# One decoder layer in a five-stage pipeline: setup work moved between engines, and the order of every engine written anew

## The chip, the cores and the metric

The kernel runs on one core of a Trainium2 chip. A core has TensorE (matrix products, transposes), VectorE, ScalarE, GpSimd and SyncE, which here only starts transfers. Each runs its own instructions in their written order, and they wait for each other on semaphores. The metric is the device time of one execution in microseconds (us); lower is better.

## The reference

32 sequences of 128 tokens with 256 channels, in float32, go through self attention, cross attention and a mixture of 8 experts, each behind a layer norm and each added to its input:

```python
x = x + _L0_attn_ref(_layernorm(x), Wq, bq, Wk, bk, Wv, bv, Wo, bo)
x = x + _L0_xattn_ref(_layernorm(x), ctx_1024, ctx_1024, ...)   # 16 heads, window of 64 tokens to each side
x = x + _L0_ffn_ref(_layernorm(x), router_w, expert_weights)    # top 2 of 8 experts
```

The self attention is an unusual one. The softmax runs over the queries (`axis=2`), the result for a key is its sum of weights times its own value, and heads are cut by a plain reshape:

```python
scores = jnp.einsum('neax,nebx->neab', Q, K)
A = jax.nn.softmax(scores, axis=2)
Out = jnp.einsum('neab,neax->neax', A, V)
```

The router takes a softmax over 8 logits and picks the two largest; the output is the sum of two experts' products, each with its probability added, weighted by the normalized two.

## The kernel before

Two sequences form a group, so there are 16 groups. Five stages work on five groups at once: PROJECT (norm 1 and q1, k1, v1), SELF (self attention, o1, norm 2), CROSS (k2, q2, v2, cross attention), ROUTE (o2, norm 3, router, first expert products) and EXPERTS (the last expert products, the output). Step i runs stage s on group i - s. There are 20 steps, 0 to 19: the first five and the last four are written out, 5 to 15 are a loop on the engine. Steps 4 to 15 run all five stages; they are called full passes here.

Every product is done in three parts, to keep float32's precision on rounded operands: an operand is split into a high part (rounded, by ScalarE: `high_...`) and a low part (what rounding left, by VectorE: `low_...`), and TensorE adds high x high, high x low and low x high. The weights are split once in the same way (`split_...`).

The names in an order: `turn_h1` transposes the normalized group through TensorE; `project_k1` and the like are products with weights, in two halves; `self_scores(u)` and `cross_scores(u)` (s0 to s7, c0 to c7) are scores of two heads; VectorE takes their maxima (`self_max`, `cross_max`), ScalarE their exponentials (`self_exps`, `cross_exps`, line 590); `self_weights(u)` sums by key; `cross_turn(u)` (t0 to t7) transposes cross weights, ScalarE and VectorE copy them in turn, `cross_attend(u)` (a0 to a7) multiplies by v2; `experts_half(h)` (e0 to e15) are halves of the products f0 to f7 (line 1430), which VectorE and ScalarE with GpSimd add up (`sum_first`; `scale_second` and `sum_second`).

SyncE copies the heads of q and k into operands that are zero elsewhere, with six small transfers each (`lay_k1`, line 365): four need the high part, the last two of k (or q) the low part. For that the operands must be cleared once: GpSimd does it with five memsets (line 529), and SyncE waits for the first four (`zeros_ready`) before its first lay. `spread_w` copies the sums of self weights to the token rows, where GpSimd multiplies them with v1 (`weigh_v`, line 537).

PSUM has seven banks for all this. The table `BANK_USERS` lists the users of the banks in the order of a step, with the stage and the bank; who takes a bank waits for the one ahead of it in the table to be read. The order of the work is set by this table and by a written list of calls for each engine at the end of its `iteration`.

Before step 0's products the weights must be loaded and split. Three come first (`split_first`); the other five and the router (`split_later`) and the experts' (line 610 and 867) come in step 0 behind q1. The biases by channel are scaled once (line 1102).

## Time and profile before

| | us |
|---|---|
| median of 3 runs (774.23 to 776.77) | 776.54 |
| the profiled execution | 776.02 |
| its span, first to last instruction | 774.2 |
| TensorE busy | 684.5 (88%) |
| VectorE busy | 639.4 (83%) |
| ScalarE busy | 594.8 (77%) |
| GpSimd busy | 209.6 (27%) |
| chain that ended last: TensorE, VectorE, issue, ScalarE | 57%, 18%, 8%, 7% of the span |

The span is what the trace covers; the execution takes 1.8 us more. Busy shares are means over the filling, the full passes and the draining. The chain that ended last is followed back from the last instruction, at each step to what released it.

### The profile page before, as it was taken

The numbers are of one execution on the slowest core, as the hardware profiler recorded it, in microseconds if no ns is written. First come the engines' busy times: TensorE is split into PE (matmuls) and PEld (weight loads), VectorE is DVE, ScalarE is ACT, GpSimd is POOL, SyncE is SP. The second block draws the span as 40 slices with busy tenths as digits, with TensorE's granted clock in tenths as the row PEclk, the third lists the DMA queues.
The fourth block names the chain that finished last, engine by engine and source line by source line (L and its number), as shares of the span: only waits on it lengthen the run. The fifth ranks groups of instructions, "written<-read, shape, count | busy, mean of one in ns | idle before, by whom it ended". The sixth has DMA issues, their size and how long they took to land.

```text
span 774.2 us, 21156 instructions
## 1 busy us (share of the span) xinstructions
PE 684.5 (88%) x5954; PEld 571.7 (74%) x5954; DVE 639.4 (83%) x2519; ACT 594.8 (77%) x2610; POOL 209.6 (27%) x296
## 2 busy tenths in 40 slices
PE   3167788999999999999999999999999999989777
PEld 3156676888878787878878787878888787867565
DVE  3736898888888998988888999988888889876743
ACT  3554888787888889787878888897878888884722
POOL 4412020231414131321414140422314141313133
PEclk9667999999999999999999999999999999999888
DMA  6604343233342333223242433322232423312000
GB/s 181 186 14 126 102 114 107 65 84 97 83 124 81 109 96 96 73 81 96 63 122 81 119 85 109 82 82 81 76 101 82 123 81 109 83 30 79 19 1 27
DMA packets 79337, 68.68 MB, mean 89 GB/s; under 512 B 12984, under 2 KB 79296, under 8 KB 79296
## 3 DMA queue, kind: packets, MB, share of 16 engines
q1 hardware_dynamic: 79296, 68.20, 31.6%
q8 instruction: 18, 0.29, 0.2%
q14 instruction: 23, 0.19, 0.1%
HBM read 13.38 MB, written 4.19 MB: 23 GB/s over the span
## 4 chain that ended last, share of the span: by engine, by line
PE 57%; DVE 18%; issue 8%; ACT 7%; SPq 5%; DMA 3%; POOL 2%; DVEq 0%; ACTq 0%; POOLq 0%
PE bank L1430 24%; PE bank L1302 7%; DVE bank L885 7%; PE bank L1290 7%; PE bank L1375 4%; PE bank L1280 4%; PE bank L1331 4%; PE bank L1391 4%; DVE nmax L885 3%; ACT space L590 3%; SPq L365 2%; PE small L1349 2%; ACT space L664 1%; SPq L419 1%; DVE v L1072 1%
## 5 line engine op out<-in xcount | busy, mean ns | idle before, releaser
L590 ACT ACTIVATE space<-bank,nmax 128x128 f32<-128x128 f32 x1024 | 362.3, 413 | 17.1 <-PE small L1349 8.0
L590 ACT ACTIVATION_READ_ACCUMULATOR space<-bank,nmax 128x1 f32 x1024 | 259.2, 254 | 0.0
L1430 PE MATMUL bank<-w_experts,turned_h 128*128 128x512 f32 x768 | 211.0, 410 | 1.3 <-ACT r_exp L681 1.0
L1430 PEld LDWEIGHTS bank<-w_experts,turned_h 128*128 128x128 f32 x768 | 138.7, 193 | 31.5 <-issue 7.1
L885 DVE CUSTOM_DVE_ANT_0 bank<-bank,mask 128x128 f32<-128x128 f32 x512 | 132.0, 321 | 8.3 <-PE bank L1363 5.9
L516 POOL TENSOR_TENSOR space<-space 128x256 f32<-128x256 f32 x128 | 94.9, 742 | 56.5 <-ACT space L664 44.8
L1375 PE MATMUL bank<-ident,space 128*128 128x128 f32 x512 | 80.6, 281 | 13.3 <-ACT space L590 7.2
L832 DVE TENSOR_REDUCE nmax<-bank 128x4 f32<-128x512 f32 x128 | 86.0, 673 | 3.0 <-PE bank L1331 3.0
L1375 PEld LDWEIGHTS bank<-ident,space 128*128 128x128 f32 x512 | 59.6, 143 | 27.4 <-issue 12.5
L909 DVE SCALAR_TENSOR_TENSOR space<-bank,r_c,space 128x256 f32<-128x256 f32 x128 | 61.3, 479 | 22.0 <-ACT space L674 12.2
L664 ACT ACTIVATE space<-bank,r_c 128x256 f32<-128x256 f32 x128 | 54.4, 484 | 22.6 <-PE bank L1430 22.6
L885 DVE DVE_READ_ACCUMULATOR2_ANT nmax<- 128x1 f32 x512 | 71.4, 139 | 0.0
L1363 PE MATMUL bank<-ks,qs 128*128 128x256 f32 x256 | 56.8, 318 | 15.5 <-DVE q_split L806 13.6
L1290 PE MATMUL bank<-turned_in,w_k 128*128 128x256 f32 x384 | 59.4, 301 | 10.0 <-DVE w_v L791 5.6
L1331 PE MATMUL bank<-qs,ks 128*128 128x256 f32 x256 | 49.3, 321 | 19.0 <-DMA qs<-q_split 17.2
L473 POOL TENSOR_TENSOR x_o<-x_in,brow 128x512 f32<-128x512 f32 x16 | 20.6, 1284 | 156.4 <-DVE stats L813 148.5
L1290 PEld LDWEIGHTS bank<-turned_in,w_k 128*128 128x128 f32 x384 | 51.9, 201 | 13.1 <-DVE w_v L791 6.0
L1302 PE MATMUL bank<-w_o,turned_o 128*128 128x256 f32 x384 | 57.8, 294 | 4.1 <-DVE turned_o L1022 2.5
L468 POOL TENSOR_SCALAR rstd<-moments 128x2 f32<-128x2 f32 x48 | 10.5, 218 | 184.4 <-DVE moments L819 184.4
L537 POOL TENSOR_TENSOR o<-v,w_tok 128x512 f32<-128x512 f32 x16 | 16.9, 1059 | 155.0 <-DMA w_tok<-w_row 155.0
L1302 PE MATMUL bank<-w_v,turned_in 128*128 128x256 f32 x384 | 58.6, 289 | 0.0
L1363 PEld LDWEIGHTS bank<-ks,qs 128*128 128x128 f32 x256 | 38.4, 195 | 25.3 <-DVE q_split L806 16.4
(116 smaller groups left out, 1257.5 us busy)
## 6 DMA issues: line engine op xcount, KB each, us to landing
qs<-q_split SPq DMA_DIRECT2D x192, 128.0 KB, 2.5
ks_in<-k_split SPq DMA_DIRECT2D x96, 128.0 KB, 2.4
ks<-k_split SPq DMA_DIRECT2D x96, 128.0 KB, 2.4
x_in<-in_x SPq DMA_DIRECT2D x16, 256.0 KB, 2.7
c_in<-in_ctx SPq DMA_DIRECT2D x16, 256.0 KB, 3.0
out<-space SPq DMA_DIRECT2D x16, 256.0 KB, 2.2
space<-in_L_ffn_expert_weights SPq DMA_DIRECT2D x3, 512.0 KB, 6.8
w_tok<-w_row SPq DMA_DIRECT2D x64, 4.0 KB
```

The lines of the kernel that those rows point to most:

```text
L516: nc.gpsimd.tensor_tensor(y[:, 1, :], y[:, 1, :], scaled[:, e % 4, :], ALU.add)\
L590: last = nc.scalar.activation(e[:, u % SLOTS, hh, b, :], scores[:, col:col + P], ACT.Exp, bias=nmax[:, u, hh * PAIR + b:hh * PAIR + b + 1] ...
L664: nc.scalar.activation(scaled[:, e % 4, :], bank[:, bank_of(f"f{2 * q + 1}"), (e % 2) * D:(e % 2 + 1) * D], ACT.Copy, scale=r_c[:, 1, e:e ...
L832: nc.vector.tensor_reduce(nmax[:, u, :], scores.rearrange("p (s a) -> p s a", a=P), AX.X, ALU.max, negate=True).then_inc(maxed, 1)
L885: last = nc.vector.tensor_tensor_reduce(block, block, mask[:], 1.0, MASKED, ALU.add, ALU.min, nmax2[:, u, s:s + 1])
L909: nc.vector.scalar_tensor_tensor(out=y[:, 0, :], in0=bank[:, bank_of(f"f{2 * q}"), (e % 2) * D:(e % 2 + 1) * D], scalar=r_c[:, 0, e:e + 1] ...
L1290: last = nc.tensor.matmul(bank[:, bank_of(name), m * TOK2:(m + 1) * TOK2], weights[:, wp, c, m * P:(m + 1) * P], turned[:, xp, c, :], star ...
L1302: last = nc.tensor.matmul(bank[:, bank_of(name), b * D:(b + 1) * D], turned[:, xp, c, b * TOK:(b + 1) * TOK], weights[:, wp, b, c, :] if l ...
L1331: last = nc.tensor.matmul(bank[:, bank_of(f"s{u}"), hh * TOK2:(hh + 1) * TOK2], ks1[:, e, :], qs1[:, :, :, t:t + 8], start=True, stop=True)
L1363: last = nc.tensor.matmul(bank[:, bank_of(f"c{u}"), hh * TOK2:(hh + 1) * TOK2], qs2[:, e, :], ks2[:, :, e, :], start=True, stop=True)
L1375: last = nc.tensor.transpose(bank[:, bank_of(f"t{u}"), col:col + P], e2[:, u % SLOTS, hh, b, :], ident[:])
L1430: last = nc.tensor.matmul(bank[:, bank_of(f"f{f}"), :], turned_h3[:, xp, c, b * TOK:(b + 1) * TOK], WE[:, wp, c, col:col + 2 * D], start=( ...
```

## The change

It comes with these words: GpSimd clears the operands behind the first deviation; first low parts in front of the bias scaling; experts' weights split in the second pass. What the code does: three pieces of setup move. GpSimd's clearing of the operands goes from the end of step 0's list to the place right behind the deviations, and its clearing of v2 to step 1. The scaling of the biases is cut out of `normalize1` and stands ahead of it, and `split_first` stands behind `normalize1`, ahead of h1's low part. The experts' weights are cut out of `split_later` into `split_experts`, which runs in step 1 (`i == SELF`); `split_later` itself now stands ahead of k1's and q1's parts. Beside that the lists of all engines but GpSimd's are in a new order for every step, and the table of banks with them (two of its lines are shown).

```diff
 BANK_USERS = [
-    ("c5", CROSS, 4), ("t1", CROSS, 0), ("attended", CROSS, 1), ("t2", CROSS, 6), ("turn_o1", SELF, 0),
-    ("c6", CROSS, 5), ("t3", CROSS, 2), ("c7", CROSS, 6), ("t4", CROSS, 3), ("f0", ROUTE, 2), ("o1", SELF, 0),
+    ("c4", CROSS, 0), ("c5", CROSS, 4), ("attended", CROSS, 1), ("t2", CROSS, 6), ("c6", CROSS, 5),
+    ("t3", CROSS, 3), ("c7", CROSS, 6), ("f0", ROUTE, 2), ("turn_o1", SELF, 0), ("t4", CROSS, 3),
...
 # SyncE
                 lay_q2()
+                load_context()
                 spread_w()
+                lay_k1()
+                lay_q1()
                 store()
-                lay_k1()
-                load_context()
-                lay_q1()
                 load_x()
 # GpSimd
                 def clear_v2():
-                    if isinstance(i, int) and i == PROJECT:
+                    if isinstance(i, int) and i == SELF:
                         pool.wait_ge(w_low, 8 + 2 * C)
...
                 deviation3()
+                clear_operands()
                 sum_second()
                 residual2()
                 weigh_v()
+                clear_v2()
                 residual1()
                 deviation2()
-                clear_operands()
-                clear_v2()
 # ScalarE
                         split_high(names[FIRST_WEIGHTS:])
+
+                def split_experts():
+
+                    if isinstance(i, int) and i == SELF:
                         act.wait_ge(experts_in, 2 * C * 16)
                         for k in range(2 * C):
                             nc.scalar.activation(e_half(0, k), e_raw[k], ACT.Copy).then_inc(w_high, 1)
...
                 self_exps(0)
+                self_exps(1)
                 high_k2()
-                self_exps(1)
...
                 high_h1()
+                split_later()
                 self_exps(6)
                 router_exps()
                 self_exps(7)
                 high_k1()
-                high_q1()
-                split_later()
                 cross_exps(0)
                 cross_exps(1)
+                high_q1()
+                split_experts()
                 copy_turned(0)
...
 # VectorE
+                def split_experts():
+
+                    if isinstance(i, int) and i == SELF:
                         dve.wait_ge(falling_ready, EX)
...
                         normalize(0, gp, x_in)
+
+                def scale_biases():
                     if isinstance(i, int) and i == PROJECT:
...
                 low_k2()
+                self_max(5)
+                scale_biases()
                 sum_first(2)
                 low_q2()
-                self_max(5)
                 normalize3()
                 normalize1()
                 self_max(6)
+                split_first()
...
-                self_invert(5)
-                split_first()
-                cross_max(0)
                 self_invert(6)
                 route_share()
+                cross_max(0)
+                cross_max(1)
                 self_invert(7)
+                split_later()
                 route_top(0)
-                cross_max(1)
-                route_equal(0)
                 low_k1()
-                route_key(0)
                 copy_w_row()
                 cross_max(2)
+                route_equal(0)
                 cross_max(3)
                 low_q1()
+                route_key(0)
+                copy_turned(1)
+                split_experts()
                 cross_max(4)
+                cross_max(5)
+                add_v1()
...
 # TensorE
                 experts_half(13)
+                project_v2(0)
+                self_scores(6)
+                turn_h3()
                 experts_half(14)
                 experts_half(15)
-                turn_h3()
                 project_v2(1)
                 turn_h1()
+                self_scores(7)
...
                 project_q1(0)
-                project_q1(1)
+                cross_scores(2)
                 self_weights(5)
                 self_weights(6)
                 self_weights(7)
-                cross_scores(2)
+                project_q1(1)
+                cross_turn(0)
                 cross_scores(3)
                 project_v1(0)
-                cross_turn(0)
+                cross_turn(1)
                 cross_scores(4)
                 cross_scores(5)
-                cross_turn(1)
+                cross_attend(0)
+                cross_attend(1)
+                cross_turn(2)
                 project_v1(1)
...
```

ScalarE in step 0: `k_split` and `q_split` are the high parts of k1 and q1, `w_o` to `w_o` the later weights.

```order
 L563 ACTIVATE w_v<-space 128x512
 L572 ACTIVATE turned_in<-bank 128x512
-L581 ACTIVATE k_split<-bank,bcol 128x2x128 x2
-L581 ACTIVATE q_split<-bank,bcol 128x2x128 x2
 L563 ACTIVATE w_o<-space 128x512
 L563 ACTIVATE w_q<-space 128x256 x2
```

```order
 L563 ACTIVATE w_o<-h 128x512
 L563 ACTIVATE w_o<-x 128x512
-L610 ACTIVATE w_experts<-space 128x1024 x3
-L610 ACTIVATE w_experts<-v 128x1024
+L581 ACTIVATE k_split<-bank,bcol 128x2x128 x2
+L581 ACTIVATE q_split<-bank,bcol 128x2x128 x2
 L590 ACTIVATE space,sum<-bank,nmax 128x128 x24
```

The parts of k1 and q1 moved behind the later weights, and the experts' weights are gone from step 0.

VectorE at the start of step 0, before: `h` is the normalized group, `bcol` the scaled biases, `w_q` to `w_v` the first low parts, `turned_in` the low part of turned h1.

```order
L813 BN_STATS stats<-x_in 128x6 x2
L819 BN_AGGR moments<-stats 128x2 x2
L826 TENSOR_SCALAR h<-x_in,moments,rstd 128x256 x2
L1102 TENSOR_SCALAR bcol<-bcol_raw 128x2 x4
L798 TENSOR_TENSOR turned_in<-bank,turned_in 128x512
L791 SCALAR_TENSOR_TENSOR w_q<-space,w_q 128x256 x2
L791 SCALAR_TENSOR_TENSOR w_k<-space,w_k 128x256 x2
L791 SCALAR_TENSOR_TENSOR w_v<-space,w_v 128x512
```

The same place now:

```order
L818 BN_STATS stats<-x_in 128x6 x2
L824 BN_AGGR moments<-stats 128x2 x2
L1113 TENSOR_SCALAR bcol<-bcol_raw 128x2 x4
L831 TENSOR_SCALAR h<-x_in,moments,rstd 128x256 x2
L796 SCALAR_TENSOR_TENSOR w_q<-space,w_q 128x256 x2
L796 SCALAR_TENSOR_TENSOR w_k<-space,w_k 128x256 x2
L796 SCALAR_TENSOR_TENSOR w_v<-space,w_v 128x512
L803 TENSOR_TENSOR turned_in<-bank,turned_in 128x512
```

The scaling moved ahead of the normalizing, and the turned group's low part behind the weights' low parts.

TensorE in step 3, from c2 on (the full passes have the same order), before: `ks,qs` are cross scores (c2, c3, then c4, c5), `ident,space` the turns t0 and t1, `w_v` the first half of v1. In brackets stands what a row waits for; `emptied_q1` is q1's low part, which frees q1's bank.

```order
L1363 MATMUL bank<-ks,qs 128x256 [waits self_exped]
L1363 MATMUL bank<-ks,qs 128x256
L1363 MATMUL bank<-ks,qs 128x256 [waits emptied_v2]
L1363 MATMUL bank<-ks,qs 128x256
L1302 MATMUL bank<-w_v,turned_in 128x256 [waits r_exped,emptied_turn_h1]
L1302 MATMUL bank<-w_v,turned_in 128x256 x5
L1375 MATMUL bank<-ident,space 128x128 [waits cross_exped]
L1375 MATMUL bank<-ident,space 128x128 x3
L1363 MATMUL bank<-ks,qs 128x256 [waits emptied_k1]
L1363 MATMUL bank<-ks,qs 128x256
L1363 MATMUL bank<-ks,qs 128x256 [waits emptied_q1]
```

Now, from q1's second half on (c2 stands ahead of it): t0, c3, v1's first half, t1, c4.

```order
L1303 MATMUL bank<-turned_in,w_q 128x256 [waits emptied_turn_h1]
L1303 MATMUL bank<-turned_in,w_q 128x256 x5
L1388 MATMUL bank<-ident,space 128x128 [waits r_exped,cross_exped]
L1388 MATMUL bank<-ident,space 128x128 x3
L1376 MATMUL bank<-ks,qs 128x256 [waits self_exped]
L1376 MATMUL bank<-ks,qs 128x256
L1315 MATMUL bank<-w_v,turned_in 128x256 [waits cross_exped,emptied_turn_h1]
L1315 MATMUL bank<-w_v,turned_in 128x256 x5
L1388 MATMUL bank<-ident,space 128x128 [waits cross_exped]
L1388 MATMUL bank<-ident,space 128x128 x3
L1376 MATMUL bank<-ks,qs 128x256 [waits emptied_q1]
```

The row that waits for q1's low part was c5, behind c4; it is c4 now, behind t1.

## Rows read from the trace of the kernel before

**Rows 1.** Busy time of each engine, its instructions, TensorE's clock: the full passes.

```profile
144.40:660.40 516.00, 494.74 (x4468) 417.10 (x4464) 465.74 (x1872) 435.14 (x1945) 146.94 (x204) 1.00 0.33 92
```

**Rows 2.** TensorE in time, one pass: start, us, line, count [idle before, releaser].

```profile
298.04 0.63 PE L1375 MATMUL bank<-ident,space 128*128 128x128 f32 x4 [0.29 <-ACT space L590]
...
299.87 0.50 PE L1363 MATMUL bank<-ks,qs 128*128 128x256 f32 x2 [0.97 <-DVE q_split L806]
300.21 0.60 PE L1375 MATMUL bank<-ident,space 128*128 128x128 f32 x4
300.56 0.96 PE L1302 MATMUL bank<-w_v,turned_in 128*128 128x256 f32 x6
...
304.01 0.63 PE L1375 MATMUL bank<-ident,space 128*128 128x128 f32 x4 [0.51 <-DVE v L842]
```

**Rows 3.** All engines in time, the start.

```profile
5.99 0.73 DVE L826 TENSOR_SCALAR h<-x_in,moments,rstd 128x256 f32<-128x256 f32 x2 [1.25 <-POOL rstd L470]
...
9.81 0.38 DVE L1102 TENSOR_SCALAR bcol<-bcol_raw 128x2 f32<-128x2 f32 x4 [3.08 <-DMA bcol_raw<-in_L_xattn_bk]
...
13.82 1.27 POOL L473 TENSOR_TENSOR x_o<-x_in,brow 128x512 f32<-128x512 f32 x1 [7.87 <-DMA brow<-in_L_xattn_bo]
...
15.04 1.80 POOL L529 MEMSET ks_in<- 128x2048 f32 x1
...
19.46 0.63 ACT L563 ACTIVATE w_o<-space 128x512 fp32r<-128x512 f32 x1 [0.53 <-DMA x_o<-in_L_xattn_Wv]
...
21.98 3.51 POOL L529 MEMSET ks<- 128x4096 f32 x1
...
23.20 0.62 ACT L563 ACTIVATE w_o<-x 128x512 fp32r<-128x512 f32 x1
...
25.34 0.17 DVE L860 TENSOR_TENSOR router_t<-small,router_t 128x16 fp32r<-128x16 f32 x1
...
25.61 3.82 SPq L365 DMA_DIRECT2D ks_in<-k_split  x6
...
35.23 2.07 PE L1331 MATMUL bank<-qs,ks 128*128 128x256 f32 x8 [15.26 <-DMA qs<-q_split]
```

**Rows 4.** VectorE, GpSimd and ScalarE in the same pass; r_hot's durations in ns.

```profile
293.03 0.17 DVE L931 RECIPROCAL r_rsum<-r_sum 128x2 f32<-128x2 f32 x1 [0.67 <-ACT r_exp L681]
...
297.95 0.33 DVE L885 CUSTOM_DVE_ANT_0 bank<-bank,mask 128x128 f32<-128x128 f32 x1
...
298.94 0.87 DVE L806 SCALAR_TENSOR_TENSOR q_split<-bank,bcol,q_split 128x256 fp32r<-128x256 f32 x2
...
301.45 0.77 DVE L968 TENSOR_TENSOR r_hot<-falling,r_first 128x16 f32<-128x16 f32 x1
...
301.13 1.06 POOL L537 TENSOR_TENSOR o<-v,w_tok 128x512 f32<-128x512 f32 x1 [8.19 <-DMA w_tok<-w_row]
...
295.66 0.84 ACT L581 ACTIVATE q_split<-bank,bcol 128x256 fp32r<-128x256 f32 x2 [0.54 <-PE bank L1290]
...
299.12 0.65 ACT L650 ACTIVATE space<-bank 128x512 f32<-128x512 f32 x1
...
L968 DVE TENSOR_TENSOR r_hot<-falling,r_first x32: 163/172/795, 129.2 to 758.2; 128x16 f32<-128x16 f32 x32
```

**Rows 5.** VectorE in time: the experts' weights (step 0), and step 1.

```profile
26.64 3.50 DVE L867 TENSOR_TENSOR w_experts<-space,w_experts 128x1024 fp32r<-128x1024 f32 x3 [1.12 <-ACT w_experts L610]
...
57.89 0.69 DVE L842 TENSOR_TENSOR v<-bank,brow 128x512 f32<-128x512 f32 x1 [4.42 <-POOL o L537]
59.62 0.69 DVE L798 TENSOR_TENSOR turned_o<-bank,turned_o 128x512 fp32r<-128x512 f32 x1 [1.04 <-ACT turned_o L572]
```

**Rows 6.** The drain: ScalarE, TensorE, and a stretch as in rows 1.

```profile
715.50 0.60 ACT L572 ACTIVATE turned_h<-bank 128x512 fp32r<-128x512 f32 x1 [3.09 <-PE bank L1280]
...
755.79 13.64 PE L1430 MATMUL bank<-w_experts,turned_h 128*128 128x512 f32 x48 [1.00 <-ACT r_exp L681]
...
755.79:761.00 5.21, 5.21 (x13) 4.15 (x14) 3.57 (x23) 0.91 (x2) 0.00 (x0) 0.53 0.02 8
```

More of the change, by code:

```diff
@@ L42 @@
     ("turn_h2", CROSS, 3), ("k2", CROSS, 1), ("o2", ROUTE, 2), ("q2", CROSS, 3), ("s4", SELF, 4),
[L43 to L50 removed]
+    ("f4", EXPERTS, 5), ("s5", SELF, 2), ("f5", EXPERTS, 0), ("f6", EXPERTS, 1), ("v2", CROSS, 5),
+    ("s6", SELF, 3), ("turn_h3", ROUTE, 4), ("f7", EXPERTS, 2), ("turn_h1", PROJECT, 0), ("s7", SELF, 6),
+    ("logits", ROUTE, 4), ("k1", PROJECT, 1), ("c0", CROSS, 2), ("c1", CROSS, 5), ("q1", PROJECT, 0),
+    ("c2", CROSS, 6), ("t0", CROSS, 4), ("c3", CROSS, 3), ("v1", PROJECT, 2), ("t1", CROSS, 5),
+    ("c4", CROSS, 0), ("c5", CROSS, 4), ("attended", CROSS, 1), ("t2", CROSS, 6), ("c6", CROSS, 5),
+    ("t3", CROSS, 3), ("c7", CROSS, 6), ("f0", ROUTE, 2), ("turn_o1", SELF, 0), ("t4", CROSS, 3),
+    ("t5", CROSS, 4), ("o1", SELF, 0), ("f1", ROUTE, 5), ("t6", CROSS, 0), ("f2", ROUTE, 3), ("t7", CROSS, 6),
+    ("f3", ROUTE, 4), ("turn_r", CROSS, 6),
 ]
@@ L768, in iteration @@
                 cross_exps(4)
+                cross_exps(5)
                 high_o1()
-                cross_exps(5)
                 cross_exps(6)
+                copy_turned(4)
                 cross_exps(7)
-                copy_turned(4)
+                copy_turned(6)
                 base()
                 spread_r()
-                copy_turned(6)
                 scale_second(0)
@@ L1186, in iteration @@
                 low_o2()
+                self_max(1)
                 low_h2()
-                self_max(1)
                 statistics1()
@@ L1250, in iteration @@
                 route_invert()
-                add_x1()
                 route_weights()
-                copy_turned(5)
+                statistics_x1()
                 route_spread()
                 route_sum()
-                statistics_x1()
+                aggregate_x1()
                 route_done()
                 invert_r()
-                aggregate_x1()
+                copy_turned(7)
                 sum_first(0)
-                copy_turned(7)
+                normalize2()
                 sum_first(1)
-                normalize2()
                 divide_o2()
@@ L1514, in iteration @@
                 project_q2(0)
+                self_scores(4)
                 project_q2(1)
-                self_scores(4)
+                experts_half(8)
                 self_scores(5)
-                experts_half(8)
                 experts_half(9)
@@ L1546, in iteration @@
                 self_weights(7)
-                cross_scores(2)
+                project_q1(1)
+                cross_turn(0)
                 cross_scores(3)
                 project_v1(0)
-                cross_turn(0)
+                cross_turn(1)
                 cross_scores(4)
                 cross_scores(5)
-                cross_turn(1)
+                cross_attend(0)
+                cross_attend(1)
+                cross_turn(2)
                 project_v1(1)
-                cross_attend(0)
-                cross_turn(2)
-                turn_o1()
-                cross_scores(6)
-                turn_router()
-                cross_attend(1)
-                cross_turn(3)
-                cross_attend(2)
-                cross_scores(7)
+                cross_scores(6)
+                cross_turn(3)
+                cross_scores(7)
+                cross_attend(2)
+                experts_half(0)
+                turn_router()
+                turn_o1()
+                experts_half(1)
                 cross_turn(4)
-                experts_half(0)
                 cross_attend(3)
+                cross_turn(5)
                 project_out1(0)
-                experts_half(1)
-                cross_turn(5)
                 project_out1(1)
-                cross_turn(6)
                 experts_half(2)
                 experts_half(3)
-                experts_half(4)
                 cross_attend(4)
                 cross_attend(5)
+                cross_turn(6)
+                experts_half(4)
+                cross_turn(7)
                 experts_half(5)
-                cross_turn(7)
                 experts_half(6)
```

34 lines of the change are left out of this document (12 added, 22 removed).

## Prediction

> **What bounds the kernel now.** I read the busy times by stage first, then one pass of the loop in order of time, then both ends. Of the span of 774.2 us, 516.0 (from 144.4 to 660.4) are twelve full passes, steps 4 to 15, 43.0 each [rows 1]. TensorE is busy in them for 494.7 at a granted clock of 1.00; VectorE for 465.7, ScalarE for 435.1. So in the loop TensorE sets the time, and only what it waits for can be won. In the pass from 273.5 to 316.5 it waits three times [rows 2]: 0.29 for an exponential ahead of t0, 0.97 for VectorE's low part of q1 ahead of c5, 0.51 for the value bias ahead of t3. That is 1.77, and 43.0 - 1.77 = 41.2 is its work, which agrees with 494.7/12. The first 144.4 us fill the pipeline and the last 113.8 drain it; there single chains bind. The first of them [rows 3] goes from the bias loads to GpSimd's x_o at 13.82, over its memsets to 25.5, to SyncE's lay of k1 at 25.61, and TensorE starts the first scores at 35.23.
>
> **The start (step 0).** GpSimd's five memsets no longer stand behind x_o, which waited for the biases until 13.82, but directly behind the first deviation, which VectorE uses at 5.99 [rows 3]. The four that SyncE waits for took from 15.04 to 25.49 = 10.45 us, so they are over at about 16.4. Taken alone that frees the lay of k1 nine microseconds earlier. But ScalarE now rounds the five later weights ahead of k1's high part: these landed at 19.46, and their rounding ends at 23.82 [rows 3]. A high part in two halves takes 0.84 [rows 4], so k1's is ready at 24.7, where SyncE's lay started at 25.61 before: 0.9 is won, not nine. SyncE needs the low part of k1 only for the last two of six copies; VectorE splits the later weights first (to 25.5, as before) and has that low part, 0.87 like q1's, at 26.4, while four copies at 3.82/6 = 0.64 last until 27.2. So nothing is added there, and the first scores start at about 34.3.
>
> The words of the change (first low parts in front of the bias scaling) and VectorE's order do not agree: the low parts stand behind the scaling, and the first normalizing now stands behind it too. The scaling waited for its load until 9.81, so normalizing moves from 5.99 to 10.2. The turn, its two parts and k1's products follow it, and end at about 17. ScalarE's wait for the later weights hides this, since it reads k1's bank at 23.8 at the earliest. Without that cover k1's high part would start some 0.8 later than its old 16.6.
>
> **The experts' weights (step 1).** On VectorE they cost 3.50/3 = 1.17 each, 4.6 in all [rows 5], on ScalarE 1.0 each just ahead; before, both lay in step 0's wait for the copies. In step 1 they now stand behind q1's parts and ahead of v1's bias and o1's low part. VectorE was idle there for 4.42 and 1.04 us [rows 5]. In the new order q1's second half comes behind the self weights, so q1's low part ends 0.7 later, at about 54.2, the split at 59.0, and o1's low part, two operations of 0.6 later, at 60.2; it ended at 60.31. So the split costs nothing, and the 0.9 of step 0 is kept. Its bounds are 0 and +1.0: the row of self weights is copied about 1.0 earlier in the new order, and o1 could have had that. I take 0, the idle rows. GpSimd's clearing of v2 now waits for this split until 59; behind it stand x_o and the second deviation, and both need the statistics behind o1, so nothing is late.
>
> **The loop.** From the pass's first row to the router's products TensorE's old and new rows hold the same work, only in another order, and no wait of it is in either. So the router starts at the same time. VectorE's stretch from the router's reciprocal (293.03) to the end of low q1 (299.81) is full [rows 4]. The new stretch has the same operations except the router's key (0.17), which moves behind, so low q1 ends at 299.6. TensorE waited for it ahead of c5; in the new order it waits ahead of c4, which now takes q1's bank. On the way it has done t1 (0.35) in place of c4 (0.34 like c5), and it has not waited the 0.29 for t0, since ScalarE now runs the first two cross exponentials ahead of q1's high part. So it arrives at 299.87 - 0.97 - 0.29 = 298.6 and goes on at 299.66, a wait of 1.05, and is 0.21 ahead of the old order. The 0.51 for the value bias goes, since v1's bank is now taken by f0, which comes later than t3 did. Behind c4 I followed each bank and each producer. The closest is o1's low part: From 299.6 VectorE has four cross maxima of 1.0 (297.95 to 298.94), four operations of 0.6 and three of 0.1, 6.7 in all, and 0.2 of wait for v1: 306.5. TensorE wants it after the sixteen pieces from c4 to t5, whose spacings in this pass add up to 7.1: 306.8. So a pass wins 0.21 + 0.51 = 0.72, and twelve win 8.6. The bounds are 1.77 x 12 = 21 won, and a loss of the size of the second rival; I take what the working gives.
>
> One row of VectorE bears on this. The router's r_hot took 0.77 where GpSimd's product with v1 ran from 301.13 to 302.19, and the median of its 32 rows is 0.172 [rows 4]; it ended as GpSimd did. In the new order it comes about 3 us later, with GpSimd idle, and I count 0.17. If it took 0.77 there as well, o1's low part would be at 307.1, 0.3 late for TensorE: +3.6 in all, 767.9. The Trainium skill, in "SBUF — State Buffer", section "Who interferes with whom", says that a VectorE operation with two SBUF inputs and a GpSimd operation that reads SBUF exclude each other; by that rule the 0.6 goes with the neighbour, and the trace's row agrees with it.
>
> SyncE lays k1 and q1 ahead of the store of the output, and loads the context first. The lays come some 2 us earlier, the store some 7 later. It still lands about 2 us ahead of the next base that waits for it, so I count zero; if it were late, the base and the first expert sums would be, which is a part of the first rival.
>
> **Steps 2 and 3** have the same order without the experts. There a wait for q2's copies binds ahead of the cross scores; k2's high part is about 1 us later, but the last copies go by its low part, which is not. I take half a pass's gain: 2 x 0.35 = -0.7 (bounds 0 and -1.6).
>
> **The drain.** The turn of h3 now stands ahead of the last expert products, so ScalarE's rounding of it, at 715.50 after a wait for that turn [rows 6], can start once these products end: 0.3 earlier, and 0.2 in the next step: -0.5. In the last step but one f0 no longer takes the router's bank, so the 1.00 us of TensorE's wait for the router's exponential at 755.79 goes: -1.0. The 48 products behind it took 13.64 us; in the first 5.21 of these the granted clock was 0.53 [rows 6], so nearly all at the level of 1.2 GHz. I keep that fall of the clock. Without it 5.2 x (1 - 0.53) = 2.4 more would be won: 761.9. The Trainium skill, in "TensorE: Matmul & The Clock Gate", Part 1, says that half speed is the default and that activity lifts it; by that the missing wait could keep the clock up, but the router's small products stay ahead of it and the trace does not show which of the two lowered it. I give it one in four.
>
> **Sum.** -8.6 (loop) - 0.9 (start) - 0.7 (steps 2, 3) - 0.5 - 1.0 (drain) = -11.7: the span goes from 774.2 to 762.5. The profiled execution took 776.02, 1.8 more than its span, and lies 0.07% under the median of 776.54, so I forecast 764.3.
>
> **Rivals.** First, the loop keeps its 43.0, because a new wait of 0.7 stands where I took something for ready: 764.3 + 8.6 = 772.9. For it: VectorE has only (516.0 - 465.7)/12 = 4.2 us of slack in a pass. Against it: behind c4 nothing that I followed comes closer than 0.2.
>
> Second, slower. ScalarE's high part of q1 now stands behind two cross exponentials, which took the 2.6 us from 296.5 to 299.12 [rows 4]. It ended at 296.5, 0.54 of it after a wait, and now ends at 296.5 + 2.6 - 0.54 = 298.6; VectorE comes to the low part at 299.6 - 0.87 = 298.7. Only 0.1 us lies between. For each microsecond that ScalarE is late there, TensorE waits one longer ahead of c4, in all twelve passes. From 0.8 late on the loop loses; at 1.4 late it has lost 0.6 x 12 = 7.2 over the old one: 764.3 + 8.6 + 7.2 = 780.1. For it: the second exponential hangs on VectorE's second cross maximum. Against it: ScalarE was idle for 0.54 ahead of q1's high part and no longer is.
>
> Third, more is won: half of the wait for q1's low part goes too, and the new order has fewer switches between kinds of products. 1.5 a pass: 764.3 - 0.78 x 12 = 755.
>
> Fourth, the start does not do what it says, since the later weights bind it alone and land later than 19.46: +0.9, 765.2. This moves the sum and not its sign.
>
> **Chances.** The forecast (760 to 769, with the clock and r_hot in it) 0.55, the loop unchanged (771 to 775.5) 0.14, slower 0.15, more won 0.12, the rest 0.04. About 0.3%, 2.3 us, can be told from no change here, so faster means under 774.2. Faster: 0.55 + 0.12 + some 0.08 of the unchanged loop = 0.75; same 0.08; slower 0.17. From half of the third rival to the end of the first the range is 755.5 to 776; the forecast's own is 760 to 769.
>
> **What would show it.** Right: passes of 42.3; one wait of about 1.0 for q1's low part ahead of the cross scores, and none for the value bias; SyncE's first lay at 24.7, released by ScalarE's k1 and not by GpSimd; the first scores at 34.3; no wait ahead of the last 48 products. Wrong: passes of 43.0 or more, with a wait of TensorE for o1's low part, or of VectorE for ScalarE's q1; or o1's low part of step 1 later than 59.4.

## The result, and the profile after

The changed kernel takes 765.7 us (median of 4 runs, 762.69 to 767.32; a fifth execution later: 762.88), before 776.0: a ratio of 0.9866, 95% interval 0.9826 to 0.9906. The forecast was 764.3. The profiled execution took 764.24, its span is 762.5, 11.7 shorter than before, which is the sum that was forecast; the median lies 1.4 above the forecast. The parts of the sum came out differently, and most of what follows is about that.

The page of after, parts 1 and 4 (compare the table of before):

```profile
PE 681.3 (89%) x5954; PEld 572.4 (75%) x5954; DVE 652.2 (86%) x2519; ACT 597.5 (78%) x2610; POOL 211.1 (28%) x296
...
PE 64%; DVE 16%; issue 9%; ACT 5%; SPq 3%; DMA 1%; POOL 1%; DVEq 1%; ACTq 0%; POOLq 0%
```

TensorE's share of the chain grew from 57 to 64%: the loop waits less. But VectorE is busy for 12.8 us more than before (652.2 against 639.4), with the same work. Some 9.3 of them are three groups that are met below: the bias scaling (7.6 longer), the first normalizing (0.8) and the split of the experts' weights (0.9). Another 3.9 lie in the full passes, most of it in two tiny operations of the router (the part on the loop shows them).

I cut the span at six marks of TensorE that both kernels have: its start, 35.23, 68.17, 146.60, 662.78 and its end in before, its start, 36.64, 70.62, 146.97, 653.76 and its end in after. Times in us; the last column is what the prediction had for that stretch.

| stretch | before | after | change | forecast |
|---|---|---|---|---|
| start to the first scores | 35.23 | 36.64 | +1.41 | -0.9 |
| to the turn of h2 in step 2 | 32.94 | 33.98 | +1.04 | 0 |
| to step 4 (first k2 product) | 78.43 | 76.35 | -2.08 | -0.7 |
| twelve full passes, to step 16 | 516.18 | 506.79 | -9.39 | -8.6 |
| drain, to the end of the span | 111.42 | 108.74 | -2.68 | -1.5 |
| sum | 774.2 | 762.5 | -11.70 | -11.7 |

The loop first. A stretch of after as in [rows 1] (start and end, its length, busy time of TensorE, its weight loads, VectorE, ScalarE, GpSimd, then TensorE's clock), and all waits of TensorE in it:

```profile
146.97:653.76 506.79, 492.69 (x4465) 416.23 (x4465) 470.05 (x1873) 437.42 (x1945) 147.62 (x204) 1.00 0.34 93
```

```profile
PE bank L1376 <- DVE q_split L811: 11.3, 12, 1.1
PE bank L1293 <- ACT o L638: 2.7, 11, 0.3
```

The same view of before, over its twelve passes (us in total, times, the longest):

```profile
PE bank L1363 <- DVE q_split L806: 11.6, 12, 1.0
PE bank L1375 <- DVE v L842: 6.1, 12, 0.5
PE bank L1375 <- ACT space L590: 3.5, 12, 0.3
```

The waits for the value bias and for t0's exponential are gone, the one for q1's low part is as long as it was, and a small one of 0.2 has come, for ScalarE's operation ahead of the last turn of a pass (`spread_r`, line 638): 21.2 became 14.0. That is 7.2 of the 9.4; the other 2.2 is TensorE's busy time (494.92 to 492.69). In the pass that [rows 2] show:

```profile
297.88 0.74 PE L1376 MATMUL bank<-ks,qs 128*128 128x256 f32 x4 [0.92 <-DVE q_split L811]
```

The start of after, all engines in time, against [rows 3]:

```profile
5.97 1.80 POOL L529 MEMSET ks_in<- 128x2048 f32 x1
7.72 5.25 POOL L529 MEMSET qs<- 128x4096 f32 x2
9.37 8.01 DVE L1113 TENSOR_SCALAR bcol<-bcol_raw 128x2 f32<-128x2 f32 x4 [4.57 <-DMA bcol_raw<-in_L_xattn_bk]
12.91 3.51 POOL L529 MEMSET ks<- 128x4096 f32 x1
16.37 0.96 POOL L529 MEMSET rsum<- 128x1040 f32 x1
...
17.46 1.57 DVE L831 TENSOR_SCALAR h<-x_in,moments,rstd 128x256 f32<-128x256 f32 x2
...
25.40 0.84 ACT L581 ACTIVATE k_split<-bank,bcol 128x256 fp32r<-128x256 f32 x2 [0.23 <-PE bank L1303]
26.33 4.52 SPq L365 DMA_DIRECT2D ks_in<-k_split  x6
...
36.64 1.22 PE L1344 MATMUL bank<-qs,ks 128*128 128x256 f32 x4 [8.26 <-DMA qs<-q_split]
```

The bias scaling, four operations on 2 numbers a lane that took 0.38 [rows 3], now spans 8.01, under GpSimd's memsets, and ends when they end (16.37 + 0.96 = 17.33). The normalizing starts behind it at 17.46 and not at 10.2, and everything to the first scores is late. In three other traces with the same step 0 (after_again, bank_swap, router_bank) the first scores come at 37.17 to 37.36, so the loss there is 1.9 to 2.1 and not 1.4.

### The profile page after: what moved, and what is told of

It is laid out like the page before. It is cut to its first block, busy times and chain, and to the rows that moved or that the text cites. A ratio compares the mean times of both kernels' runs of the same rounds, so it can differ in the third digit from the quotient of the medians.

```text
span 762.5 us, 21135 instructions
## 1 busy us (share of the span) xinstructions
PE 681.3 (89%) x5954; PEld 572.4 (75%) x5954; DVE 652.2 (86%) x2519; ACT 597.5 (78%) x2610; POOL 211.1 (28%) x296
## 4 chain that ended last, share of the span: by engine, by line
PE 64%; DVE 16%; issue 9%; ACT 5%; SPq 3%; DMA 1%; POOL 1%; DVEq 1%; ACTq 0%; POOLq 0%
PE bank L1443 18%; PE bank L1303 10%; PE bank L1315 8%; PE bank L1388 6%; PE bank L1293 6%; PE bank L1404 4%; PE bank L1344 4%; PE bank L1376 4%; PE small L1362 3%; DVE bank L894 3%; PE bank L1422 3%; ACT space L590 2%; SPq L365 2%; DVE nmax L894 2%; DVE stats L818 1%
## 5 line engine op out<-in xcount | busy, mean ns | idle before, releaser
L590 ACT ACTIVATE space<-bank,nmax 128x128 f32<-128x128 f32 x1024 | 369.3, 436 | 21.4 <-DVE nmax L837 10.6
L590 ACT ACTIVATION_READ_ACCUMULATOR space<-bank,nmax 128x1 f32 x1024 | 278.5, 276 | 0.0
L1443 PEld LDWEIGHTS bank<-w_experts,turned_h 128*128 128x128 f32 x768 | 136.3, 190 | 29.3 <-issue 5.6
L894 DVE DVE_READ_ACCUMULATOR2_ANT nmax<- 128x1 f32 x512 | 73.4, 143 | 0.1
L654 ACT ACTIVATE space<-bank 128x512 f32<-128x512 f32 x64 | 43.2, 674 | 31.8 <-PE bank L1388 31.8
L1344 PE MATMUL bank<-qs,ks 128*128 128x256 f32 x256 | 53.0, 324 | 11.0 <-DMA qs<-q_split 8.3
L1315 PE MATMUL bank<-w_o,turned_o 128*128 128x256 f32 x384 | 55.0, 294 | 5.0 <-DVE turned_o L1031 2.5
```

The lines of the kernel that those rows point to most:

```text
L590: last = nc.scalar.activation(e[:, u % SLOTS, hh, b, :], scores[:, col:col + P], ACT.Exp, bias=nmax[:, u, hh * PAIR + b:hh * PAIR + b + 1] ...
L894: last = nc.vector.tensor_tensor_reduce(block, block, mask[:], 1.0, MASKED, ALU.add, ALU.min, nmax2[:, u, s:s + 1])
L1315: last = nc.tensor.matmul(bank[:, bank_of(name), b * D:(b + 1) * D], turned[:, xp, c, b * TOK:(b + 1) * TOK], weights[:, wp, b, c, :] if l ...
L1344: last = nc.tensor.matmul(bank[:, bank_of(f"s{u}"), hh * TOK2:(hh + 1) * TOK2], ks1[:, e, :], qs1[:, :, :, t:t + 8], start=True, stop=True)
L1443: last = nc.tensor.matmul(bank[:, bank_of(f"f{f}"), :], turned_h3[:, xp, c, b * TOK:(b + 1) * TOK], WE[:, wp, c, col:col + 2 * D], start=( ...
```

## Experiments

**order_only.** The setup as before, everything else as after.

```diff
 # GpSimd: clear_operands(), clear_v2() again last;  ScalarE: split_later(), split_experts() behind high_q1()
 # VectorE:
                 normalize1()
+                scale_biases()
...
                 self_invert(5)
+                split_first()
...
                 copy_turned(3)
+                split_later()
+                split_experts()      # i == PROJECT
```

> The new orders of the five engines, the new table of banks and SyncE's new order, with the whole setup where it stood before (GpSimd's memsets behind x_o, bias scaling behind the first normalizing, experts' weights split in step 0). Theory (the start lost, the orders won): the bias scaling takes 0.4 again and not 8.0, first scores at 35.2 (before 35.23, after 36.64), the turn of h2 in step 2 at 68.2 at the latest (after 70.62), passes of 42.2 to 42.3 as in after, and nothing of the 2.45 that after is late at that turn is absorbed later: span 762.5 - 2.45 = 760.0, 761.8 in all, 0.3% under after. Rival (absorbed): steps 2 and 3 wait for something that the delay does not move, so step 4 begins at 147.0 as in after, and the time is that of after, 764 to 765.7.

Measured: 760.84 (759.58 to 761.99), ratio 0.9821 (0.9802 to 0.9839). All five executions lie under all five of after (762.69 to 767.32). First scores at 35.26, turn of h2 at 66.14, step 4 at 142.41 (after 146.97), twelve passes in 506.64. The theory holds and the delay is not absorbed. Of the 4.6 by which step 4 begins earlier than in after's trace, some 2 are TensorE's clock in step 1, which was at its higher level here (after_again takes that up). The new orders and banks make the whole gain, and the three moves of the setup take some 2 to 5 us of it back: 4.9 by the medians of the two kernels, 2.1 by the ratio of the next run.

**setup_only.** The old orders and banks, with the three moves alone.

```diff
 # GpSimd
                 deviation3()
+                clear_operands()
...
 # VectorE
+                scale_biases()
...
                 normalize1()
...
```

> The old orders and the old table of banks with only the three moves of the setup (GpSimd's memsets directly behind the first deviation, bias scaling ahead of the first normalizing, later weights ahead of k1 and q1, experts' weights split in step 1). Theory (the memsets hold VectorE's scaling and normalizing): the scaling runs from 9.4 to 17.4, first scores at 36.6, turn of h2 in step 2 at 70.6, loop unchanged at 43.0 a pass, so 2.4 slower than before: 778.4. Rival 1, my prediction: the start wins 0.9, 775.1. Rival 2 (absorbed by step 4): 776.0, no difference.

Measured: 776.56 (12 executions, 773.01 to 781.03), ratio 1.0027 (1.0005 to 1.0049): slower, by 1.0 us by the medians and by 0.4 to 3.8 by the interval. The theory's 2.4 lies in it, so the sign is shown and the size is not decided. Its trace has the mechanism (the first scores at 36.65). The stretch to the turn of h2 was then 1.57 shorter than in before's trace, since TensorE's clock was higher there (k1's products of step 1 took 1.66 instead of 2.90), which after_again takes up.

**port_free.** After, with another form of the two operations that stood under the memsets.

```diff
-    nc.vector.tensor_scalar(bcol[...], bcol_raw[...], w_scale[n], None, ALU.mult)
+    nc.vector.scalar_tensor_tensor(out=bcol[...], in0=bcol_raw[...], scalar=w_scale[n] - 1.0,
+                                   in1=bcol_raw[...], op0=ALU.mult, op1=ALU.add)
...
+    # the first normalizing: (x - mean) * rstd with rstd broadcast as in1
```

> The changed kernel, where the four bias scalings and the first normalizing alone are another form of VectorE instruction, one that takes two tensors (raw x (s - 1) + raw; (x - mean) x the reciprocal deviation read as a second tensor). Nothing moves in any order. Theory (GpSimd's memsets keep VectorE's one-tensor form out, and only that form): the scalings end within 1 us of the load at 9.4, the normalizing at about 11 instead of 19.0, ScalarE's k1 ends 24.7, SyncE lays k1 from 24.7, first scores at 34.3 as predicted, 2.3 earlier than in after: about 762.0. Rival (the scaling waits for a late load, or VectorE is held from any access while GpSimd clears): the scalings still end at about 17.4, first scores at 36.6, time as after, 764 to 765.7.

The start of port_free, all engines in time:

```profile
7.63 5.25 POOL L529 MEMSET qs<- 128x4096 f32 x2
9.55 0.37 DVE L1118 SCALAR_TENSOR_TENSOR bcol<-bcol_raw 128x2 f32<-128x2 f32 x4 [4.83 <-DMA bcol_raw<-in_L_xattn_bk]
9.96 0.88 DVE L832 SCALAR_TENSOR_TENSOR h<-x_in,moments,rstd 128x256 f32<-128x256 f32 x2
...
24.60 3.83 SPq L365 DMA_DIRECT2D ks_in<-k_split  x6
...
34.26 2.08 PE L1350 MATMUL bank<-qs,ks 128*128 128x256 f32 x8 [13.80 <-DMA qs<-q_split]
```

Same place, same data, same memsets beside them: 0.37 instead of 8.01, so neither the load nor GpSimd as such held the scaling, but the form of the instruction beside a memset. The lay starts at 24.60 (forecast 24.7) and the scores at 34.26 (34.3). The time is 763.41 (761.7 to 766.13), ratio 0.9852 (0.9828 to 0.9875), 1.4 over the expectation; it can't be told from after's by these runs. The stretch to the turn of h2 took 34.71 in its profiled execution (after 33.98), at the lower clock again: k1's products of step 1 took 2.93.

**experts_back.** After, with the experts' weights split in step 0.

```diff
                 def split_experts():      # on ScalarE and on VectorE
...
-                    if isinstance(i, int) and i == SELF:
+                    if isinstance(i, int) and i == PROJECT:
```

> The changed kernel with the experts' weights split in step 0 again (behind q1's parts on ScalarE and VectorE), the rest as in after. Theory (the split in step 1 cost 1.0 there): GpSimd's product with v1 takes 1.06 again instead of 1.79, o1's products of step 1 follow their turn as in before (2.5 from the end of the product with v1 to them, after 3.57), so from the first scores to the turn of h2 in step 2 it takes 33.0 as in before, after 34.0; in step 0 the split holds VectorE until about 35, so the value bias and the copy of k1 come later and the first scores up to 0.6 later. Rival (the split is hidden in step 1 as I predicted, and that second is lost elsewhere): that stretch stays 34.0.

One execution, 762.27. First scores at 37.48: 0.84 later than in after's trace, 0.12 later than in after_again's, so what the split costs in step 0 is not shown. Then 30.86 to the turn of h2 (after 33.98), 2.1 less than the 33.0 that the theory had; after_again takes that up. Step 1 of after, and then of experts_back:

```profile
56.08 4.36 DVE L876 TENSOR_TENSOR w_experts<-space,w_experts 128x1024 fp32r<-128x1024 f32 x3 [0.17 <-ACT w_experts L614]
57.56 1.79 POOL L537 TENSOR_TENSOR o<-v,w_tok 128x512 f32<-128x512 f32 x1 [16.12 <-DMA w_tok<-w_row]
...
62.10 0.68 DVE L803 TENSOR_TENSOR turned_o<-bank,turned_o 128x512 fp32r<-128x512 f32 x1
...
62.92 2.90 PE L1315 MATMUL bank<-w_o,turned_o 128*128 128x256 f32 x12 [2.39 <-DVE turned_o L803]
```

```profile
56.90 1.06 POOL L537 TENSOR_TENSOR o<-v,w_tok 128x512 f32<-128x512 f32 x1 [14.63 <-DMA w_tok<-w_row]
...
59.79 0.69 DVE L803 TENSOR_TENSOR turned_o<-bank,turned_o 128x512 fp32r<-128x512 f32 x1 [1.04 <-ACT turned_o L572]
...
60.63 2.90 PE L1315 MATMUL bank<-w_o,turned_o 128*128 128x256 f32 x12 [1.50 <-DVE turned_o L803]
```

From the end of GpSimd's product to o1's products it is 3.57 with the split and 2.67 without, and the product itself is 0.73 longer beside it: both parts of the theory are there.

**after_again.** After, not altered, profiled once more.

> The changed kernel, not altered, for a second profile. In after, TensorE's clock in step 1 was at the lower level for most of k1's and half of q1's products (12 products of k1 took 2.93, in order_only and experts_back 1.7), which is some 1.7 of the 3.1 us by which step 1 is longer in after than in experts_back. Theory (the clock there is a matter of the execution and not of the program): k1's products of step 1 take either 1.7 or 2.9, and only the rest, 1.4, is the experts' split. Rival (the program's timing sets it): 2.9 again, and the stretch from the first scores to the turn of h2 in step 2 is 34.0 again.

762.88. k1's twelve products of step 1, in after and then in after_again:

```profile
48.03 2.93 PE L1303 MATMUL bank<-turned_in,w_k 128*128 128x256 f32 x12 [1.42 <-DVE turned_in L803]
```

```profile
48.72 1.68 PE L1303 MATMUL bank<-turned_in,w_k 128*128 128x256 f32 x12 [1.40 <-DVE turned_in L803]
```

The same program, 1.25 apart: the granted clock over these products is 0.50 in the first and 1.00 in the second, its two levels of 1.2 and 2.4 GHz. The stretch to the turn of h2 is 32.00 instead of 33.98, so that is a matter of the execution. Against experts_back at the same clock the split costs 32.00 - 30.86 = 1.14, and not 3.1. Other runs at that clock agree: 32.03 in bank_swap and 32.00 in router_bank, which have the split in step 1, 30.88 in order_only, which has not. Two pieces make it up: from the end of GpSimd's product to o1's products it is 3.56 here against 2.67, and the product takes 1.29 against 1.06, together 1.12. Before's trace (2.90) and after's (2.93) both have the lower clock over k1's products, so the table compares like with like there, but for some 0.2 by which the lower level lasts longer in after.

**bank_swap.** After, with four places of the table exchanged.

```diff
-    ("t3", CROSS, 3), ("c7", CROSS, 6), ("f0", ROUTE, 2), ("turn_o1", SELF, 0), ("t4", CROSS, 3),
-    ("t5", CROSS, 4), ("o1", SELF, 0), ("f1", ROUTE, 5), ("t6", CROSS, 0), ("f2", ROUTE, 3), ("t7", CROSS, 6),
+    ("t3", CROSS, 2), ("c7", CROSS, 6), ("f0", ROUTE, 3), ("turn_o1", SELF, 0), ("t4", CROSS, 2),
+    ("t5", CROSS, 4), ("o1", SELF, 0), ("f1", ROUTE, 5), ("t6", CROSS, 0), ("f2", ROUTE, 2), ("t7", CROSS, 6),
```

> The changed kernel with four places of the table of banks exchanged: the turns t3 and t4 take bank 2 behind the value projection v1, and the first expert sums f0 bank 3; f2 follows to bank 2. No engine's order moves. Theory (the wait for the value bias went because v1's bank passed from t3 to f0): VectorE adds v1's bias from 300.54 to 301.15 in the pass shown and TensorE comes to t3 at 300.58, so a wait of about 0.6 for VectorE's v stands ahead of t3 in every pass again; passes 42.8 instead of 42.2, 12 x 0.6 = 7 in all, about 771. Rival (the new order alone took that wait away, or a later wait absorbs it): passes stay at 42.2 to 42.3 and the time at 764 to 766.

786.35 (785.2 to 788.38), ratio 1.0149 (1.0117 to 1.0181): far more than either said. TensorE's waits over its twelve passes:

```profile
PE bank L1376 <- DVE q_split L811: 11.3, 12, 1.1
PE bank L1293 <- DVE space L918: 10.4, 12, 0.9
PE bank L1388 <- DVE v L847: 7.6, 12, 0.6
PE bank L1293 <- ACT o L638: 2.6, 11, 0.2
```

The wait for the value bias is back, 0.64 in every pass as computed. But my exchange made a second one: f2 in bank 2 stands in front of the next step's first user of that bank, the turn of the context, which waits 0.86 for VectorE's sum of f2. A pass is 526.98 / 12 = 43.9. So the row shows the theory and the total does not test it.

**router_bank.** After, with the logits in the bank that f0 takes next.

```diff
-    ("logits", ROUTE, 4), ("k1", PROJECT, 1), ("c0", CROSS, 2), ("c1", CROSS, 5), ("q1", PROJECT, 0),
+    ("logits", ROUTE, 2), ("k1", PROJECT, 1), ("c0", CROSS, 4), ("c1", CROSS, 5), ("q1", PROJECT, 0),
```

> The changed kernel with the router's logits and the first cross scores c0 exchanged in the table of banks, so that the logits stand in bank 2, which f0 takes later, as f0 did in before. No engine's order moves. Theory (f0 waited for the router's exponential because both took one bank): a wait of TensorE of about 1.0 for ScalarE's exponential stands again ahead of the last 48 expert products, and they end 1.0 later behind the router's products; the twelve passes keep their 42.2. Rival (the wait went with the new order of the products): no wait there, last stretch 25.7 from the last o1 products to the end as in after.

One execution, 766.85. The last 48 products, in after and then in router_bank:

```profile
744.68 12.98 PE L1443 MATMUL bank<-w_experts,turned_h 128*128 128x512 f32 x48
```

```profile
747.55 12.73 PE L1443 MATMUL bank<-w_experts,turned_h 128*128 128x512 f32 x48 [1.00 <-ACT r_exp L685]
```

The 1.00 is back, the passes keep 506.81, and from the last o1 products to the last product it takes 26.58 instead of 25.70. The shared bank made that wait. The total says nothing of it: steps 2 and 3 alone took 3.2 longer than in after's trace, at a granted clock of 0.92 instead of 0.96.

**early_lay.** If GpSimd's memsets no longer stand in VectorE's way, both they and k1's parts can be early.

```diff
 # port_free, and
 # ScalarE: split_later() behind high_q1(), then split_experts() (i == PROJECT)
 # VectorE: scale_biases() behind normalize1(); split_first() behind self_invert(5); split_later() behind copy_turned(3)
                 copy_w_row()
+                split_experts()      # i == SELF
```

> New orders and banks of the loop; GpSimd clears the operands directly behind the first deviation as in after, but the bias scaling and the first normalizing are the two-tensor form of port_free and stand in before's order, ScalarE and VectorE split the later weights behind k1 and q1 as in before, ScalarE rounds the experts' weights in step 0 and VectorE splits them in step 1 behind the copy of the token weights. Theory (the memsets gated the first lay in before, ScalarE's later weights gate it in after): k1's high part is ready at about 17.5, SyncE's queue is free of loads at 18.2 and lays k1 then, instead of 25.6 in order_only; the first scores come 9.6 later as in before, at 27.8, 7.4 earlier than in order_only; with order_only's 760.8 that gives about 753.5, and 755 if the split in step 1 costs 1.5 again. Rival 1 (the lays collide with the loads of the later and the experts' weights and VectorE's split of the later weights, needed before the first exponentials, ends at about 26): first scores at 29 to 31, 756 to 758. Rival 2 (the start is absorbed by steps 1 to 3): no better than order_only.

758.54 (757.54 to 762.38), ratio 0.9789 (0.9759 to 0.9819). SyncE lays k1 from 18.35 as expected, but the first scores came at 32.71 in the profiled execution (the slowest of the six): rival 1, and worse than it said. The transfers were late, as the next run confirms (KB each, median us to landing, from 14 to 34 us):

```profile
space<-in_L_ffn_expert_weights SPq DMA_DIRECT2D x3, 512.0 KB, 6.9
ks_in<-k_split SPq DMA_DIRECT2D x6, 128.0 KB, 6.3
```

**late_experts.** The same, with the experts' loads behind the lays.

```diff
 # SyncE, step 0
                 load_x()
+                load_experts()
 # ScalarE
                 high_k1()
+                split_experts()      # i == SELF
...
```

> early_lay, where SyncE issues the four loads of the experts' weights (2 MB) behind the first lays of k1 and q1 and the next x, instead of ahead of the lays, and ScalarE rounds them in step 1 behind k1. In early_lay's trace the 16 transfer engines were busy without a break from 14 to 32.5 us, a lay took 6.3 (k1) and 5.5 (q1) from issue to landing where order_only's took 2.5, and the first scores came at 32.71 though the lays were issued from 18.35. Theory (the lays stood behind the experts' loads): a lay lands in 2.5 again, SyncE is free sooner and lays k1 from 17.5, when ScalarE's k1 ends, first scores 9.6 later as in before, at about 27.1, 5.6 earlier than in early_lay: 758.5 - 5.6 = 753. Rival (the first scores are then held by VectorE, which splits the later weights until 25.5 ahead of the copy of k1, or the experts' weights come too late for step 1): first scores at 29 or later, 755 to 758.5.

754.48 (752.34 to 755.2), ratio 0.9733 (0.9713 to 0.9754): faster than before and than after. The transfers of k1's lay land in 2.4 each, and the first scores stand at 27.77:

```profile
17.80 3.82 SPq L361 DMA_DIRECT2D ks_in<-k_split  x6
...
27.77 1.62 PE L1356 MATMUL bank<-qs,ks 128*128 128x256 f32 x6 [6.74 <-DVE ks L1203]
```

What released them is VectorE's copy of k1, behind its split of the later weights, so the rival's mechanism binds too, 0.7 later than the theory had it.

## Why the prediction was right in the sum and not in its parts

**The loop: right in mechanism, with terms missed on both sides.** -8.6 forecast, -9.39 measured. The one large wait left is TensorE's for q1's low part ahead of c4, 0.92 where I had 1.05; none is left for the value bias. Its price and its cause, v1's bank, came back in bank_swap (0.64). But the waits together gave 7.2 and not 8.6, since q1's wait is as long as before (11.3 against 11.6 in twelve passes) and a new one of 2.7 has come that I had not seen. The 2.2 us of TensorE's busy time that I did not count make up for it; why the same products take less is open, and the third rival's "fewer switches between kinds of products" is not tested. The second rival, ScalarE late with q1, would have been a longer wait ahead of c4; there is none.

r_hot, counted at 0.17, took 0.176 at most in after, where [rows 4] had one of 0.77, so that rival of +3.6 is out. But the hold itself is not gone. It moved to another tiny operation of the router with two inputs, `r_c`, which now stands beside GpSimd's x_o and ends as that does: 12.4 us in the twelve passes where it was 2.0, while r_hot went from 11.3 to 4.0. In the same pass, all engines:

```profile
309.44 1.28 POOL L473 TENSOR_TENSOR x_o<-x_in,brow 128x512 f32<-128x512 f32 x1 [9.51 <-DVE stats L818]
309.74 1.02 DVE L1020 TENSOR_TENSOR r_c<-r_eq,r_wh 128x16 f32<-128x16 f32 x1
...
311.08 0.91 ACT L678 ACTIVATE space<-x,r_bias 128x256 f32<-128x256 f32 x2 [1.28 <-DVE r_key L1026]
311.90 0.61 ACT L638 ACTIVATE o<-rsum 128x512 f32<-128x512 f32 x1
...
312.64 0.65 PE L1293 MATMUL bank<-ident,o 128*128 128x128 f32 x4 [0.23 <-ACT o L638]
```

ScalarE waits 1.28 for `r_key`, VectorE's copy that follows r_c, line 638 stands behind it, and TensorE waits 0.23 for that. So the new 2.7 hangs, by this chain, on a hold of 0.85 at r_c: the rival that I had for r_hot came true at another operation, at a somewhat lower price. No run takes that hold away, so this is read from the rows and not tested.

**The start: wrong, and the one step with the wrong mechanism.** It is "the scaling waited for its load until 9.81, so normalizing moves from 5.99 to 10.2". It started at 17.46. The load was in time; VectorE was kept out by the memsets that the same change had moved there. The cover that I named, ScalarE's wait for the later weights, ended with their rounding at 25.17, and k1's products were not done by then: ScalarE waited 0.23 for them. VectorE's low part of k1 ended at 29.59 instead of 26.4: it stands behind the split of the later weights, which ended at 28.80 and not at 25.5, because the router's weights are turned by TensorE behind v1's products, and those were late too. That held back the last two copies of k1. +1.4 instead of -0.9. In port_free, where VectorE is not held, every later number of that paragraph is met within 0.2. The Trainium skill, "SBUF — State Buffer", section "Who interferes with whom", says that VectorE's copy, cast and tensor_scalar can, in modes that use two ports, contend with GpSimd for a shared port pair, and that whoever comes second then waits for the whole instruction of the other. The traces agree for tensor_scalar, even on 2 numbers a lane (8.01 against 0.37), but in after it was held over several instructions, not one. That it is this port pair is the Trainium skill's account; the runs show that the form of the instruction decides. I had weighed that section of the skill for r_hot and not for the two operations that the change puts under five memsets.

**The experts' split: mis-sized.** 0 was taken, with +1.0 as the upper bound; 1.14 was measured at like clocks. "VectorE was idle there" was read from rows of before [rows 5], and for before's order it was right. In setup_only, which has that order, the split fits into the idle time: from the end of the product (57.64) to o1's products it is 2.67, as in experts_back without the split.

```profile
56.39 1.25 POOL L537 TENSOR_TENSOR o<-v,w_tok 128x512 f32<-128x512 f32 x1 [14.94 <-DMA w_tok<-w_row]
56.65 2.08 DVE L876 TENSOR_TENSOR w_experts<-v,w_experts 128x1024 fp32r<-128x1024 f32 x1
60.31 2.90 PE L1315 MATMUL bank<-w_o,turned_o 128*128 128x256 f32 x12 [1.50 <-DVE turned_o L803]
```

In the new order q1's low part comes later, as I had seen, and 0.1 was left by my sum. What I put at nothing is that GpSimd's product and the split slow each other down: the four pieces took 5.57 in after (4.36 + 1.21) where I had 4.6, and the product 1.79 instead of 1.06. I had weighed this pair, two inputs on VectorE beside GpSimd's product, for r_hot alone. The split ended at 61.57 instead of 59.0; 1.4 of that is only the later first scores, which move o1 as well.

**Steps 2 and 3, and the drain: right in sign, too small.** -2.08 where I had -0.7, 0.5 beyond the bound of -1.6: these steps gain more than a full pass does. The new orders and banks make it, since order_only has it too (76.27) and setup_only has not (78.31, before 78.43); which wait it is no run here takes apart. The stretch also moves with the clock from execution to execution: 79.14 to 79.51 in early_lay, late_experts and router_bank, at 0.92 to 0.94 where after had 0.96. In the drain the 1.0 ahead of the last products went for the reason given (router_bank). Of the rest, 1.33 lies in step 16 (41.30 to 39.97): there TensorE's waits of 1.33 for GpSimd's product with v1 ahead of o1's turn and of 1.1 for VectorE's reciprocals ahead of self weights are gone, and one of 1.73 for an exponential has come; more is not taken apart. The clock fell in the last products as forecast, to 0.67 in the first 5.2 us (0.53 before), with no wait ahead of them. It did so in every trace: 0.50 to 0.67 in the eight without that wait, 0.53 to 0.73 in the three with it (before, setup_only, router_bank). So the rival that the missing wait keeps it up is refuted.

**The sum.** Errors of +2.3 and +1.0 in front and of -1.4, -0.8 and -1.2 behind cancel to 0.0 in this one execution. That is luck, and only the marks show it: the time alone would have passed as a confirmation.

## What to carry to other kernels

When a change moves a GpSimd operation, list what VectorE runs beside it in the new place and in which form; a tiny operation can be the one that waits longest, and a two-tensor form of it may not wait at all. Compare by marks along the span, not by the total, and profile one program twice before a microsecond of the filling is explained. Before moving a small transfer earlier, look at which loads it will stand behind, and put loads that are needed late behind it.

## What the runs showed of the hardware that was not expected

- A held VectorE operation need not get in at the next end of a memset. Six traces have the scaling under the memsets: in three of them (after_again, setup_only, router_bank) it started at 9.4 to 9.6 and ended at about 13.0, with the second qs memset, though the first had ended in between. In the other three (after, experts_back, bank_swap) it ended at about 17.4, behind all five. In the first three the normalizing then took 4.56 beside the next memsets, and its two operations did get in at the next end each (3.51 and 1.13 in after_again). In after_again:

```profile
9.38 3.62 DVE L1113 TENSOR_SCALAR bcol<-bcol_raw 128x2 f32<-128x2 f32 x4 [4.59 <-DMA bcol_raw<-in_L_xattn_bk]
12.89 3.56 POOL L529 MEMSET ks<- 128x4096 f32 x1
13.08 4.56 DVE L831 TENSOR_SCALAR h<-x_in,moments,rstd 128x256 f32<-128x256 f32 x2
```

  What decides between the two is open. GpSimd lost little: its ks memset took 3.56 there, 3.51 in before [rows 3].
- TensorE's level of clock in step 1 differs between executions of one program: 12 equal products took 1.68 or 2.93.
- With all transfer engines busy on 2 MB of loads, a transfer of 128 KB, one of the six of a lay, took 6.3 us from issue to landing, 2.4 without.
